# Attention's softmax maxima: one query block in four by a difference of key halves on TensorE and its positive part on ScalarE

**Profiler page.** The page is one execution under the profiler, slowest core; times in us unless marked ns, Lnnn a source line. Parts: engine busy times, 40 slices in busy tenths (PEclk is TensorE's granted clock), DMA queues, the critical chain, the costliest instruction groups (busy, mean ns, idle before and its releaser), DMA issues.

```text
span 928.2 us, 21790 instructions
## 1 busy us (share of the span) xinstructions
PE 822.2 (89%) x6528; PEld 340.8 (37%) x6528; DVE 800.0 (86%) x1493; ACT 606.1 (65%) x798; POOL 324.9 (35%) x582
## 2 busy tenths in 40 slices
PE   2789999898989889999999989999989999999896
PEld 1355556424333333333333333333333333333333
DVE  6996878788989998999999999999999999999932
ACT  4434543223777777777777777777777777777774
POOL 1325553321333333333333333333333333333331
PEclk9889999997999999999999999999999999999999
DMA  5253322201111111111111111111111111111002
GB/s 161 68 131 109 103 73 68 68 1 37 38 38 38 39 36 36 37 36 36 37 51 47 47 36 36 36 36 36 36 36 36 37 37 36 36 46 50 14 25 69
DMA packets 43561, 45.84 MB, mean 49 GB/s; under 512 B 7516, under 2 KB 32860, under 8 KB 43528
## 3 DMA queue, kind: packets, MB, share of 16 engines
q1 hardware_dynamic: 43528, 45.43, 17.3%
HBM read 30.33 MB, written 14.68 MB: 48 GB/s over the span
## 4 chain that ended last, share of the span: by engine, by line
PE 31%; DVE 18%; issue 9%; SPq 7%; DMA 6%; ACT 4%; DVEq 1%; ACTq 0%; POOLq 0%; POOL 0%
DVE negmax L385 18%; PE psum L1053 16%; PE psum L370 9%; DMA k_stage<-in_k_rows 6%; ACT probs L1184 4%; PE psum L1036 3%; PE psum L1084 2%; SPq L351 2%; SPq L354 2%; SPq L353 1%; SPq L348 1%; SPq L358 1%; PE psum L1111 1%; DVEq L384 0%; PE psum L1098 0%
## 5 line engine op out<-in xcount | busy, mean ns | idle before, releaser
L385 DVE TENSOR_REDUCE negmax<-psum 128x1 f32<-128x512 f32 x1024 | 638.0, 683 | 60.2 <-PE psum L370 59.0
L1184 ACT ACTIVATE probs<-psum 128x1024 f32<-128x1024 f32 x512 | 496.2, 1022 | 177.9 <-PE psum L1036 177.9
L370 PE MATMUL psum<-k_stage,q_stage 63*128 63x128 bf16 (+7 forms) x1792 | 355.5, 290 | 61.4 <-DMA k_stage<-in_k_rows 17.9
L1016 POOL TENSOR_TENSOR probs<-probs,factor 128x256 f32<-128x256 f32 x256 | 187.3, 732 | 453.8 <-ACT probs L1184 453.8
L1053 PE MATMUL psum<-probs,v_stage 128*32 128x512 f32 x2048 | 273.6, 606 | 2.4 <-POOL probs L1016 1.9
L370 PEld LDWEIGHTS psum<-k_stage,q_stage 63*128 63x128 bf16 (+1 forms) x1792 | 128.7, 94 | 364.4 <-DVE negmax L385 319.0
L1036 PE MATMUL psum<-q_stage,k_stage 63*128 63x128 bf16 (+7 forms) x1792 | 211.5, 288 | 1.3 <-DMA q_stage<-m_rows 0.8
L1036 PEld LDWEIGHTS psum<-q_stage,k_stage 63*128 63x128 bf16 (+1 forms) x1792 | 97.1, 95 | 36.3 <-ACT probs L1184 9.5
L712 ACT ACTIVATE relu<-psum,bcol 128x512 f32<-128x512 f32 x32 | 21.9, 687 | 87.9 <-PE psum L635 87.9
L556 POOL TENSOR_TENSOR hid<-relu 128x512 f32<-128x512 f32 x32 | 42.6, 1348 | 101.4 <-ACT relu L716 101.3
L1053 PEld LDWEIGHTS psum<-probs,v_stage 128*32 128x32 f32 x2048 | 40.5, 108 | 54.2 <-issue 47.2
(11 more groups left out here) (94 smaller groups left out, 467.7 us busy)
## 6 DMA issues: line engine op xcount, KB each, us to landing
k_stage<-k_parts SPq DMA_DIRECT2D x64, 192.0 KB
q_parts<-parts SPq DMA_DIRECT2D x48, 128.0 KB, 2.3
k_parts<-parts SPq DMA_DIRECT2D x48, 128.0 KB, 2.3
q_stage<-q_parts SPq DMA_DIRECT2D x64, 96.0 KB
factor<-in_factors SPq DMA_DIRECT2D x32, 128.0 KB
k_stage<-in_k_rows SPq DMA_DIRECT2D x64, 48.0 KB
acc<-in_x SPq DMA_DIRECT2D x4, 512.0 KB, 5.7
out<-acc SPq DMA_DIRECT2D x8, 256.0 KB, 2.3
```

What stands on the lines that cost most here:

```text
L370: ins = nc.tensor.matmul(psum[:, bank, s0 - h * 512:s1 - h * 512], q_stage[a * HB:a * HB + rows, slot, j * P:(j + 1) * P], k_stage[a * HB: ...
L385: nc.vector.tensor_reduce(negmax[:, slot, a, j, h:h + 1], psum[:, bank, :], AX_X, ALU.max, negate=True).then_inc(half_used, 1)
L1016: nc.gpsimd.tensor_tensor(tile, tile, factor[:, slot], ALU.mult).then_inc(d_ready, 1)
L1184: nc.scalar.activation(probs[:, n % PROBS], psum[:, 2 * c:2 * c + 2, :], ACT.Exp).then_inc(e_ready, 1)
```

**Starting point.**

| | us |
|---|---|
| median of three runs (932.76 to 933.8) | 933.5 |
| the profiled execution, its own time | 930.04 |
| the profiled execution, span | 928.2 |

**Task.**

```python
B, T, C, H, D = 4, 1024, 128, 16, 8
xn = _layernorm(x)
qkv = xn @ W_qkv + b_qkv                     # q, k, v: (B, H, T, D)
alibi = jnp.minimum(idx[None, :] - idx[:, None], 0)
scores = jnp.einsum('bhtd,bhsd->bhts', q, k) * scale + slopes[:, None, None] * alibi
w = jax.nn.softmax(scores, axis=-1)
y = jnp.einsum('bhts,bhsd->bhtd', w, v)      # back to (B, T, C)
x = x + (y @ W_proj + b_proj) + ffn(xn)
```

**Patch.** For one query block in each four (j = 2 and 6) VectorE no longer reduces both halves of the keys. TensorE accumulates the difference of the two halves' scores in a pair of banks, one bank for each head, the first half's with negated queries. ScalarE writes the difference's positive part to SBUF. TensorE writes the first half's scores to a bank as before, and VectorE adds the positive part to that bank and takes the maximum of the sum in one pass, since the larger of two numbers is the first plus the positive part of their difference. So VectorE reads 28 banks a unit, 24 of them as before. GpSimd negates the queries of these blocks.

Two more things change with it. Three units lay their y side by side in one bank, and y is copied, turned and divided once for the three. All that ScalarE reads of whole banks (score pairs, differences, turned y and turned maxima) goes through the same two pairs of banks in the order of use; the three banks of the maxima hold nothing else.

```diff
+YW = D + 1
+SHARED = 2
+RING_ORDER = [(j, h, a) for j in range(CT) for h in range(2) for a in range(2) if (j, h) != (SHARED, 1)]
+RINGED = len(RING_ORDER)
+SPREAD = ((0, 4), (4, 7), (7, 11), (11, 14))
...
+    def negate_queries(pool, t, v):
+
+        slot = slot_of(v)
+        pool.wait_ge(staged[slot], fill(t, v) * (LOADS * 16))
+        pool.wait_ge(fixed, 16 * RING * 6)
+        nc.gpsimd.tensor_tensor(
+            q_minus[:, slot],
+            q_stage[:, slot].rearrange("p (g j t) -> p g j t", g=2, j=CT)[:, :, SHARED, :],
+            minus[:, :].unsqueeze(1).to_broadcast([P, 2, P]), ALU.mult).then_inc(q_negated, 1)
+
+    def difference(pe, v, j, bank, done):
+
+        slot, part = slot_of(v), j // CT
+        for h in (1 - part, part):
+            queries = q_minus[:, slot, part] if h == 0 else q_stage[:, slot, j * P:(j + 1) * P]
+            for s0, s1, form, rows in regions_by_keys(j, h):
+                for a in range(2):
+                    ins = nc.tensor.matmul(
+                        psum[:, bank + a, s0 - h * 512:s1 - h * 512],
+                        queries[a * HB:a * HB + rows],
+                        k_stage[a * HB:a * HB + rows, slot, form, s0:s1],
+                        start=(h != part), stop=(h == part), skip_group_check=True)
+        ins.then_inc(done, 1)
...
+    def ring_half(dve, t, v, a, j, h, bank, n):
+
+        dve.wait_ge(half_ready, n + 1)
+        nc.vector.tensor_reduce(negmax[:, maxima_of(t, v), j, a, h:h + 1], psum[:, bank, :], AX_X, ALU.max,
+                                negate=True).then_inc(half_used, 1)
+
+    def ring_wait(pe, n):
+        pe.wait_ge(half_used, n - 2)
...
-        y_ps = psum[:, 6]
-        IN_TURN = (7, 4, 5)
...
+        RING_BANKS = (6, 4, 5)
+        LAST_BANK = 6
+        y_ps = psum[:, 7]
+        Y_STEP, MAX_STEP = 2, 6
...
+        def items(v):
+
+            row = []
+            for i in range(NT):
+                row += [("s", i, 0), ("s", i, 1)]
+                if i % CT == 0 and v + 1 + i // CT < UNITS:
+                    row.append(("c", i // CT, 0))
+                if i == Y_STEP and begins(v) and v:
+                    row.append(("y", 0, 0))
+                if i == MAX_STEP and v + 1 < UNITS:
+                    row.append(("m", 0, 0))
+            return row
+
+        def pair_of(v, item):
+
+            return 2 * ((sum(len(items(w)) for w in range(v)) + items(v).index(item)) % 2)
...
+                        if i == 3 and not beyond(t, v + 2):
+                            steps.negate_queries(pool, t, v + 2)
                         if i == NT // 2 and not beyond(t, v + 1):
                             steps.part_maxima(pool, t, v + 1)
-                        if i == 5 and not (isinstance(t, int) and v == 0):
-                            norm_y(pool, nc.gpsimd.tensor_tensor, t, v - 1)
+                        if i == 5 and begins(v) and v:
+                            norm_y(pool, nc.gpsimd.tensor_tensor, earlier(t, v))
...
+                    kind, i, c = row[k]
+                    if kind == "s":
+                        pe.wait_ge(e_ready, u * TILE_STEPS + 2 * i + c + 1)
+                    elif kind == "c":
+                        pe.wait_ge(c_moved, 2 * u + i + 1)
+                    elif kind == "y":
+                        pe.wait_ge(yt_copied, earlier(t, v) + 1)
+                    else:
+                        pe.wait_ge(mt_copied, u + 2)
...
+                def shared_half(t, v, part):
+                    wait_pair(t, v, ("c", part, 0))
+                    pe.wait_ge(q_negated, number(t, v) + part + 1)
+                    steps.difference(pe, v + 1 + part, SHARED + CT * (1 - part), pair_of(v, ("c", part, 0)), c_filled)
+
+                def ring_halves(t, v, i, k):
+
+                    part = i // CT
+                    n = SPREAD[i % CT][0] + k
+                    if n < SPREAD[i % CT][1] and target(t, v, part):
+                        j, h, a = RING_ORDER[n]
+                        steps.ring_wait(pe, ring_count(t, v, part, n))
+                        steps.max_half(pe, t, v + 1 + part, a, j + CT * (1 - part), h, ring_bank(v, part, n))
...
-                                                   start=(i == 0), stop=(i == NT - 1))
+                                                   start=(i == 0 and begins(v)),
+                                                   stop=(i == NT - 1 and (begins(v + 1) or final(t, v))))
...
-                        max_part(0)
+                        ring_halves(t, v, i, 0)
                         if i >= LAG:
                             weigh(t, v, i - LAG)
                         elif not start:
                             weigh(t, v - 1, NT + i - LAG)
-                        max_part(1)
+                        ring_halves(t, v, i, 1)
                         scores(t, v, i, 0)
-                        max_part(2)
+                        ring_halves(t, v, i, 2)
                         scores(t, v, i, 1)
-                        max_part(3)
-                        if i == Y_STEP and not start:
-                            wait_turn(t, v, Y_TURN)
-                            turn_y(t, v - 1, bank_of(v, Y_TURN))
+                        if i % CT == 0 and target(t, v, i // CT):
+                            shared_half(t, v, i // CT)
+                        ring_halves(t, v, i, 3)
+                        if i == Y_STEP and begins(v) and v:
+                            wait_pair(t, v, ("y", 0, 0))
+                            turn_y(earlier(t, v), pair_of(v, ("y", 0, 0)))
...
+                def keep_excess(t, v, part):
+
+                    u, bank = number(t, v), pair_of(v, ("c", part, 0))
+                    act.wait_ge(c_filled, 2 * u + part + 1)
+                    if not (isinstance(t, int) and v == 0):
+                        act.wait_ge(half_used, ring_count(t, v - 1, part, SHARED_USED))
+                    nc.scalar.activation(excess[:, part], psum[:, bank:bank + 2, :], ACT.Relu).then_inc(c_moved, 1)
...
+                        if i == 0 and begins(v) and v:
+                            copy_y(earlier(t, v), u)
+                        if i == CT and begins(v - 1) and v > 1:
+                            act.wait_ge(y_done, 2 * (earlier(t, v) + 1))
+                        if i % CT == 0 and target(t, v, i // CT):
+                            keep_excess(t, v, i // CT)
+                        if i == Y_STEP and begins(v) and v:
+                            copy_yt(earlier(t, v), pair_of(v, ("y", 0, 0)))
...
+                def shared_half(t, v, part, j, a, bank, n):
+
+                    ready, moved = n + 1, 2 * number(t, v) + part + 1
+                    dve.wait_ge(c_moved, moved)
+                    dve.wait_ge(steps.half_ready, ready)
+                    dve.sem_inc(both_seen, 1)
+                    nc.vector.tensor_tensor_reduce(
+                        excess[:, part, a], psum[:, bank, :], excess[:, part, a], -1.0, FAR, ALU.add, ALU.min,
+                        steps.negmax[:, maxima_of(t, v + 1 + part), j, a, 0:1]).then_inc(half_used, 1)
+
+                def ring_halves(t, v, i):
+                    part = i // CT
+                    for n in range(*SPREAD[i % CT]):
+                        j, h, a = RING_ORDER[n]
+                        count, bank = ring_count(t, v, part, n), ring_bank(v, part, n)
+                        if j == SHARED:
+                            shared_half(t, v, part, j + CT * (1 - part), a, bank, count)
+                        else:
+                            steps.ring_half(dve, t, v + 1 + part, a, j + CT * (1 - part), h, bank, count)
+
                 for half in FIRST_HALVES[EARLY_SUM:]:
-                    steps.reduce_half(dve, 0, *half, 4 + half[1])
+                    steps.reduce_half(dve, *half, 4 + half[1])
 
                 def body(t, v):
                     for i in range(NT):
-                        for k in range(4):
-                            if half_of(t, v, i, k) is not None:
-                                steps.reduce_half(dve, *half_of(t, v, i, k), bank_of(v, half_turn(i, k)))
-                        if i == 5 and not (isinstance(t, int) and v == 0):
-                            invert_sums(t, v - 1)
+                        if target(t, v, i // CT):
+                            ring_halves(t, v, i)
```

More of the change, by code:

```diff
@@ L78 @@
 EARLY_SUM = sum(sum(v) for v in EARLY_HALVES.values())
+YW = D + 1
[3 more added lines that the diff above has]
+SPREAD = ((0, 4), (4, 7), (7, 11), (11, 14))
+SHARED_USED = RING_ORDER.index((SHARED, 0, 1)) + 1
+FAR = 3e38
+BLANKS = 6 + RING
 def wait(eng, sem, value):
@@ L125, in build @@
         factor = sb("factor", [P, RING, 2, P])
-        negmax = sb("negmax", [P, RING, 2, NT, 2])
+        negmax = sb("negmax", [P, RING + 2, NT, 2, 2])
+        q_minus = sb("q_minus", [P, RING, 2, P], BF16)
+        minus = sb("minus", [P, P], BF16)
         v_stage = sb("v_stage", [P, RING, NT, 2, VP])
@@ L241, in blank_values @@
```

(125 more changed lines are left out.)

84 lines of the change are left out of this document (36 added, 48 removed).

**After the run.** Change in run time: +4.4%.

The changed kernel takes 971.92 us (median of four runs, 970.83 to 974.18); the kernel before takes 933.65 us beside it. The ratio is 1.0437, with a 95% interval of 1.0407 to 1.0468. The prediction of 900 us, and its range up to 934 us, were wrong: the change makes the kernel slower.

What follows compares the result with a forecast made beforehand. TensorE was taken to bind at 19.3 us per head pair; with 1.4 us idle the period is 20.7 us, 1.1 less. Over some 31 periods that is 33 us: 933.5 - 33 = 900 us, range 874 to 934.

Steps and rivals of the forecast that it cites:

- VectorE binds the quiet step before: In the attention's period before the change, VectorE's 32 maxima bind at 0.62 us each, with TensorE close behind.
- its two-operand pass: On VectorE, four reads become a two-operand pass, taken as like an addition from PSUM: 692 ns against the maximum's 683.
- ScalarE's busy time per unit: Per head pair, ScalarE gains two positive parts (2.0 us) and loses copies of y (0.6 us): 16.3 becomes 17.7 us.
- TensorE's at 19.3: Per head pair, TensorE's half products change about nothing and two thirds of y's turns go: 19.3 us busy.
- VectorE's 17.8 us: Per head pair, VectorE loses four of 32 reads and four others become two-operand passes: 20.0 becomes 17.8 us.
- VectorE would not bind any more: After the change TensorE binds the period, at 19.3 us against VectorE's 17.8, so not all of VectorE's 2.2 us is gained.
- The step that failed: TensorE's idle time per period, for later staged keys and the difference taking a pair of banks twice: 1.4 us for both.
- The other side that was named: TensorE waits in order at differences and positive parts (2.0 us) and for keys: 22.4 us, about 950 us; slower given 0.17.

**Why the prediction was wrong.**

**The main cause.** The loss is the difference's turn in the two pairs of banks that ScalarE reads (a turn is one filling of a pair by TensorE and its reading by ScalarE). With the difference left out and all else as changed, the kernel took 933.12 us, the time before (ratio 1.0009), against 971.92 us with it. That run leaves out the work of the other engines on the difference too; that its turn is what costs is read from the trace. TensorE can be one pair ahead of ScalarE and no more. In a quiet step, which has no turn but its two pairs of scores, that is enough: TensorE weights the values (1.0 us) while ScalarE reads. A difference is a turn more without such work of TensorE beside it, so TensorE writes for 0.62 us and stands idle for most of one read of ScalarE's, 41.4 us over 47 differences between 330 and 870 us, or 0.88 us each.

Step by step this is nearly the whole loss. Before, five of a unit's eight steps were quiet, at 2.49 us. Three are now, at 1.97 us, and give 1.6 us. The two with a difference take 3.69 us on average and cost 2.4 us, the one with the turned maxima costs 0.3 us, and the two that wait for keys or turn y take about what they took. That makes 1.1 of the 1.2 us by which a unit grew, from 21.8 to 23.0.

Not all of such a step is waiting. In quiet steps ScalarE now reads without a gap (four exponentials in 3.92 us), and two exponentials and a positive part are 2.98 us of its time. The other 0.71 us of the 3.69 it sits idle, as TensorE comes late with the next scores. Without that a unit would take 21.6 us, by an estimate from these numbers, about what it took before; no run got rid of it.

Moving the turn did not help: with the difference issued a step later the 41.4 us in front of it vanished, 45.6 us appeared at the scores that follow in the same pair, and the kernel took 973.78 us; there TensorE also waited 8.9 us for banks of VectorE's, and what the move alone is worth was not separated. With the next scores put ahead of the weighted values it took 999.3 us, with a granted clock of 0.92 and 0.91 in stretches where it is otherwise 1.00. ScalarE has time to spare behind a positive part: 0.6 us more of reading there, from SBUF and so without a pair, cost nothing (970.06 us). Nor do GpSimd's negated queries seem to hold the difference up: in one of the 8 places of 47 where a weight load is put down as waiting for them, they were ready at 516.43 us, and the difference started at 517.17. Whether a third pair would remove the wait was not tried: the eight banks are four for the pairs, three for the maxima and one for y. The Trainium skill's page "PSUM — Partial Sum Buffer" (Specifications) counts eight banks to a partition, and its section on bank collisions says that TensorE, ScalarE and VectorE may not access one bank within the same partition at the same time. No run here shows a collision: this kernel's semaphores make TensorE wait out a read, and in the trace the difference starts 0.12 us after the end of the exponential that frees its pair.

**What was right.** That VectorE binds the quiet step before, at 0.62 us a maximum, and that it gets work taken off: its two-operand pass takes 689 ns, as the addition of that size (692 ns) had suggested, with 83 ns more to read the accumulator. A quiet step fell from 2.49 to 1.97 us. ScalarE's busy time per unit was forecast at 17.7 us and is 17.8, TensorE's at 19.3 and is 19.1. VectorE's 17.8 us became 18.6. That VectorE would not bind any more was right: of the chain that ended last it had 18% of the span before, and 0% after.

**The step that failed.** The prediction added 1.4 us per unit for TensorE's idle time, for the keys and the difference's pair together, less than the 2.0 us that stood there before, and so came to 20.7 us a unit. That term was too small: TensorE was idle 3.9 us, and the unit took 23.0. Of the 3.9 us, 2.1 are waits at the differences and behind them for the positive part (41.4 and 8.7 us over 23.4 units), 0.8 are for the keys (18.6 us), and 0.8 are at the turned maxima and y (12.9 and 6.1 us), which the prediction put at nothing though the change gives them turns of the same pairs. So waits for ScalarE are 69 us of TensorE's 93 us of idle time between 330 and 870 us; before, they were 8.3 us in the same stretch.

A likely reason, which no run tests by itself, is slack. Before, a quiet step lasted four maxima of VectorE's (2.49 us), longer than two exponentials (1.96 us), and a pair was free for a while. By shortening the quiet step to two exponentials, the change took away that slack, and at the same time put more turns on the pairs: two differences and the maxima in each unit, y in one of three.

**The other side that was named.** The prediction's strongest case for a slower kernel was this mechanism, TensorE waiting in order for ScalarE's pair at each difference and then for the positive part, priced at 22.4 us a unit and 950 us, and given 0.17. The mechanism was right, the size a little short. It put these waits at 2.0 us a unit (2.1 measured) and those for keys at 1.1 us (0.8 measured), but left out the waits at the turned maxima and y, 0.8 us.

**The other two parts.** Turning y once for three units, and giving y's and the maxima's turns to the pairs, are worth nothing together: with them alone the kernel took 933.12 us, the time before.

**What to carry to other kernels.**

Where two engines pass buffers in a ring of two, count turns, not only busy time: a turn added costs its own fill and up to one full read, unless the writing engine has other work of that length to do in between. Here moving it in the order only moved the wait. Before work goes from the engine that binds to engines with spare time, look for the buffers that the work needs and what else passes through them. ScalarE could read 0.6 us more at no cost where the read needed no pair of banks; the difference needed one.

**What the runs showed of the hardware that was not expected.**

The small minimum of the two halves on VectorE (128 x 16) took 176 ns before and 0.67 us in the changed kernel. From the groups before, and from the timeline after:

```profile
L390 DVE TENSOR_TENSOR m_min<-negmax 128x16 f32<-128x16 f32 x25 | 4.4, 176 | 3.1
```

```profile
605.17 0.72 POOL L1099 TENSOR_TENSOR probs<-probs,factor 128x256 f32<-128x256 f32 x1 [1.83 <-ACT probs L1278]
605.27 0.67 DVE L448 TENSOR_TENSOR m_min<-negmax 128x16 f32<-128x16 f32 x1
```

It starts 0.10 us into a pass of GpSimd's and ends 0.05 us after it. With the difference left out it starts as such a pass ends (346.08 us, against an end at 346.13) and takes 0.18 us. By the Trainium skill's page "SBUF — State Buffer" (SBUF: two separate sides), a VectorE operation with two SBUF inputs and a GpSimd operation that reads SBUF exclude each other for the whole instruction; the trace agrees with these times. Behind it VectorE is idle for 0.28 us until TensorE, which waited for keys, has written the next bank, so it was not tested whether it costs anything.
